# Diagonals, bias splitting and the second weight's passes at other places of the first rounds' lists

**Trace summary.** How to read it: one execution, slowest core, us unless ns; L and a number is a source line. 1 busy time by engine, 2 the same in 40 slices (tenths; PEclk the granted TensorE clock), 3 DMA queues, 4 the chain that set the end, 5 groups by cost and what they waited for, 6 DMA issues and landing times. The chain is left out here.

```text
span 400.4 us, 8099 instructions
## 1 busy us (share of the span) xinstructions
PE 292.5 (73%) x2228; PEld 247.6 (62%) x2228; DVE 356.6 (89%) x1838; ACT 272.3 (68%) x630; POOL 227.7 (57%) x376
## 2 busy tenths in 40 slices
PE   1664563596969697887969697878788787968694
PEld 0343351485848586775858485767677575858583
DVE  6997786899999999999999999999999999955673
ACT  4898755787777766857687767768585868473244
POOL 7535566756657564766767565748567676425000
PEclk9997565599999989898999989999989999976999
DMA  7583200202020200203020201102030300000001
GB/s 214 107 255 101 64 1 1 63 2 64 2 64 2 69 12 5 74 0 79 2 76 2 77 3 40 38 7 72 1 79 1 86 7 2 15 0 1 15 15 39
DMA packets 26760, 17.56 MB, mean 44 GB/s; under 512 B 3621, under 2 KB 26713, under 8 KB 26716
## 3 DMA queue, kind: packets, MB, share of 16 engines
q1 hardware_dynamic: 26716, 17.05, 15.9%
HBM read 14.95 MB, written 2.10 MB: 43 GB/s over the span
## 5 line engine op out<-in xcount | busy, mean ns | idle before, releaser
L1219 DVE MATCH_REPLACE8 wk<-top,wk 128x154 f32<-128x154 f32 x384 | 112.7, 305 | 0.0
L1213 DVE MAX8 top<-wk 128x8 f32<-128x154 f32 x384 | 94.5, 303 | 0.0
L682 PE MATMUL ps_a<-hid,diag 128*128 128x128 f32 x648 | 87.2, 283 | 0.0
L682 PEld LDWEIGHTS ps_a<-hid,diag 128*128 128x128 f32 x648 | 81.0, 192 | 1.2 <-issue 0.2
L618 PE MATMUL ps_s<-kbd,qT 128*128 128x308 f32 x124 | 48.9, 527 | 18.9 <-ACT ex L932 14.2
L932 ACT ACTIVATE ex<-ps_s,negmax 128x154 f32<-128x154 f32 x124 | 46.5, 400 | 0.4 <-DVE negmax L1203 0.3
L467 POOL TENSOR_TENSOR z<-th,yrow 128x1024 f32<-128x1024 f32 x13 | 30.7, 2359 | 23.6 <-ACT th L1013 23.6
L618 PEld LDWEIGHTS ps_s<-kbd,qT 128*128 128x128 f32 x124 | 25.2, 226 | 29.8 <-ACT ex L932 17.8
L1219 DVE MATCH_REPLACE8 wk<-top,wt 128x154 f32<-128x154 f32 x128 | 37.1, 304 | 0.0
L637 PE MATMUL ps_b<-ident,ex 128*128 128x128 f32 x124 | 23.4, 322 | 17.4 <-POOL ex L443 17.3
L451 POOL TENSOR_TENSOR hid<-hraw,dqrow 128x1024 f32<-128x1024 f32 x15 | 35.5, 2364 | 0.7 <-ACT dqrow L1054 0.7
(11 more groups left out here) (168 smaller groups left out, 697.1 us busy)
## 6 DMA issues: line engine op xcount, KB each, us to landing
wt<-in_fside_Bx8xSxS_dram SPq DMA_DIRECT2D x15, 616.0 KB, 4.6
out_dram<-res SPq DMA_DIRECT2D x16, 128.0 KB, 4.4
xs<-in_x_dram SPq DMA_DIRECT2D x1, 1536.0 KB, 8.6
hid<-in_L_ffn_w_dram SPq DMA_DIRECT2D x1, 1024.0 KB, 8.3
hid<-in_L_ffn_w_dram SPq DMA_DIRECT2D x2, 512.0 KB, 4.7
wt<-in_fside_Bx8xSxS_dram SPq DMA_DIRECT2D x2, 308.0 KB, 3.6
xs<-in_x_dram SPq DMA_DIRECT2D x2, 128.0 KB, 3.5
ctx_main<-in_ctx_dram SPq DMA_DIRECT2D x2, 128.0 KB
```

What stands on the lines that cost most here:

```text
L682: mm = pe.matmul(y_ps(s)[:, c], diag[:, c, k], hid[:, c, ds(col + k, P)], start=False, stop=(k == 2))
L1213: found[h] = step(dve.max(top8[:, h], src[:, u, h]))
L1219: ins = dve.match_replace(wk[:, u, h], top8[:, h], src[:, u, h], KNOCKED)
```

**Old kernel.**

- time, median of 3: 406.12 us (404.32 to 408.07)
- the profiled execution: 402.21 us, its span 400.4 us
- VectorE busy: 356.6 us (89%)
- TensorE busy: 292.5 us (73%)
- ScalarE busy: 272.3 us (68%)
- POOL busy: 227.7 us (57%)
- VectorE busy in 25 to 50, 50 to 75, 75 to 100, 100 to 125 us: 20.24, 20.59, 22.70, 24.70 us
- granted TensorE clock in the same stretches: 0.71, 0.57, 0.91, 1.00
- VectorE waiting for a weight's mean, 2 times: 0.9 us

**Task.**

```python
scores = einsum('bhqd,bhkd->bhqk', qh, kh)               # q = layernorm(x), 8 heads of 32
probs = softmax(scores) * (rank(attention_weight) < 32)   # the 32 largest of 154
probs = probs / (sum(probs) + 1e-5)
out = layernorm(probs @ vh) * gamma + beta
x = x + tanh(g_xattn) * out
h = bit_linear(layernorm(x), w1)     # w: round(w / mean|w|) in -1, 0, 1; x: 8 bit by its row's largest
h = silu(depthwise_conv1d(h, conv_w, conv_b))    # 3 taps along the sequence, 1024 channels
x = x + tanh(g_ffn) * bit_linear(h, w2)
```

**Modification.** Six places in the lists: the diagonals go from rounds 1 and 2 to rounds 0 and 1, ahead of the round's small steps; `bias_rest` goes from the end of rounds 1 and 2 on POOL to just before or behind `rescale_hid`; `bias_cast` from their end on ScalarE to just ahead of the second `copy_exT`; `weights_abs(1)`, its sum on TensorE and its scale on VectorE go to later places, in round 2; `values(1)` goes to round 2; and the bias rows are loaded ahead of the rows of x and the second weight. TensorE waits for `values` of its own batch alone.

```diff
--- before.py
+++ after.py
@@ -349,13 +349,13 @@
                     sp.dma_start(vrem[SLOT * j:SLOT * j + REM, b, :, j, 0:DH],
                                  ctx_in[b, P:S2].rearrange("k (g h d) -> k g h d", g=G, h=HG)[:, :, j]
                                  ).then_inc(vrem_loaded, 16)
+            sp.wait_ge(cb_zero, 1)
+            for q in BROWS:
+                sp.dma_start(cbrow[q:q + 1], conv_b.rearrange("(a n) -> a n", a=1)).then_inc(cb_loaded, 16)
             sp.dma_start(xs[:, 2:4], x_rows[:, 2:4]).then_inc(x_loaded[2], 16)
             for c in range(DC):
                 sp.dma_start(wstage[1][:, 4 * c:4 * c + 4], w2[c * P:c * P + P].rearrange("p (q m) -> p q m", m=D)
                              ).then_inc(w2_loaded, 16)
-            sp.wait_ge(cb_zero, 1)
-            for q in BROWS:
-                sp.dma_start(cbrow[q:q + 1], conv_b.rearrange("(a n) -> a n", a=1)).then_inc(cb_loaded, 16)
             sp.dma_start(xs[:, 4:NT], x_rows[:, 4:NT]).then_inc(x_loaded[3], 16)
 
             def one(i, u):
@@ -525,8 +525,13 @@
                 v, t, s, f = 1 - u, i - 1, i - 2, i + 1
                 if live(t):
                     keep_top(t, v)
+                if i == 1:
+                    diagonals(1)
+                    bias_rest(0)
                 if live(s):
                     rescale_hid(s)
+                if i == 2:
+                    bias_rest(1)
                 if live(i - LAG_OUT - 1):
                     add_output(i - LAG_OUT - 1, v)
                 if live(f):
@@ -536,12 +541,11 @@
                 if live(f):
                     make_rstd(f, 0)
                     shift(f)
-                if i in (1, 2):
-                    diagonals(i - 1)
                 if i == -1:
                     values(0)
                 if i == 0:
                     parameters()
+                    diagonals(0)
                 if live(t):
                     make_rstd(t, 1)
                     make_shift(t, 1)
@@ -552,9 +556,7 @@
                     make_rstd(t, 2)
                     make_shift(t, 2)
                     scale_diagonal(t)
-                if i in (1, 2):
-                    bias_rest(i - 1)
-                if i == 1:
+                if i == 2:
                     values(1)
 
             def drain():
@@ -587,8 +589,7 @@
             def weights_sum(k):
                 pe.wait_ge(wabs_done, k + 1)
                 if k:
-                    pe.wait_ge(o_used, 1)
-                    pe.wait_ge(kT_copied, HG * B * G)
+                    pe.wait_ge(o_used, 2)
                 pe.matmul(ps_o[:, k:k + 1], ones[:], wabs[:, k:k + 1], start=True, stop=True).then_inc(wsum_done, 1)
 
             def weights_turn(k):
@@ -773,10 +774,10 @@
                     pe.wait_ge(vrem_loaded, 16 * B * HG)
                     pe.wait_ge(wscale_done, 2)
                 else:
-                    pe.wait_ge(vmain_done, B)
+                    pe.wait_ge(vmain_done, batch(t) + 1)
 
                     pe.wait_ge(o_used, t)
-                    if t == 1:
+                    if t == 2:
                         pe.wait_ge(wscale_done, 4)
                     since(pe, h2_scaled, t - LAG_OUT + 1)
                 attend(t, 0)
@@ -802,6 +803,8 @@
                         pe.wait_ge(o_used, 1)
                         keys_turn(2)
                         keys_turn(3)
+                    if i == 2:
+                        weights_sum(1)
                     if not live(s):
                         scores(f, 0)
                 if live(y):
@@ -816,8 +819,6 @@
                 if live(t) and not (peeled and t == NT - 2):
                     first_product(t)
                     scale_row(t)
-                if i == 1:
-                    weights_sum(1)
 
             def drain():
                 t = NT - 1
@@ -1094,8 +1095,10 @@
                     copy_exT(t, 0)
                 if live(s):
                     half_tanh(s)
-                if i == 3:
-                    bias_cast(2)
+                if i in (1, 2, 3):
+                    bias_cast(i - 1)
+                if i == 2:
+                    weights_abs(1)
                 if live(t):
                     copy_exT(t, 1)
                 if later:
@@ -1109,7 +1112,6 @@
                 if later:
                     front_variance(f)
                 if i == 1:
-                    weights_abs(1)
                     weights_copy(0)
                 if i == 3:
                     weights_sign(1)
@@ -1140,8 +1142,6 @@
                 if i == NT - 1:
                     half_tanh(y)
                     copy_y(y)
-                if i in (1, 2):
-                    bias_cast(i - 1)
 
             def drain():
                 t = NT - 1
@@ -1378,9 +1378,6 @@
                     dve.wait_ge(mask_done, 2 * (i - 1))
                     row_max(i, u, 0)
                 largest(0, u, range(H))
-                if i == 2:
-                    weights(1)
-                    gate_scale(1)
                 knock_out(0, u, range(H))
                 if i == 1:
                     row_max(i, u, 0)
@@ -1398,7 +1395,11 @@
                 largest(2, u, range(4, 6))
                 spread(1, a)
                 largest(2, u, range(6, 8))
-                knock_out(2, u, range(0, 4))
+                knock_out(2, u, range(0, 2))
+                if i == 2:
+                    weights(1)
+                    gate_scale(1)
+                knock_out(2, u, range(2, 4))
                 if live(s):
                     a = widest_mid(s)
                 knock_out(2, u, range(4, 5))
```

**Estimate beforehand.** VectorE was taken to bound the kernel, idling only where something else comes late. Waits of 5.6 + 3.0 - 0.3 = 8.3 us off, 1.3 given back, made 7.0 us less: 399.1 us, range 396.0 to 403.0.

**Outcome.** Change in run time: -1.5%.

The changed kernel takes 398.75 us (median of 4 runs, 397.55 to 399.73) beside 405.22 us for the kernel before (median of 4, 402.52 to 408.07): ratio 0.985, 95% interval 0.9801 to 0.9898.

What follows compares the result with a forecast made beforehand.

Steps and rivals of the forecast that it cites:

- The waits for the row with the attention added go: First rounds, VectorE's L1227 on POOL's L477: 5.6 us of waits, those of rounds 1 and 2 shrinking to some tenths.
- The cast and the splitting of the bias cost nothing in round 1: POOL, round 1: cast-and-split ends about 0.7 us after the old start of mean_root, which the exponentials still cover.
- The waits for scores go (3.0 us): First rounds, VectorE's L1203 on L618: 3.0 us of waits go once bias splitting stands behind the masking.
- Given back in round 2: Round 2: attention result 0.8 us late for VectorE, and the second weight's scale waits perhaps 0.5 us more.
- The sum of 7.0 us: Whole kernel: 8.3 us taken off less 1.3 us given back is 7.0 us, or 399.1 us.
- What VectorE's waits lose, the end loses: Every round: its end follows VectorE's list, so time lost from VectorE's waits is lost from the end.
- The strongest way to slower: Round 2: second weight's late sum holds copy and normalised row, VectorE waits some 10 us, 408 us; slower by over 1% 0.04.

**Why the prediction was right in its sum, and which steps of it failed.**

The prediction was 399.1 us, faster; measured 398.75 us. The kernel before had taken 406.12 us when the prediction was made and took 405.22 us with one more run, so 7.0 us less were forecast and 6.5 us less measured. **The main cause:** in rounds 1 and 2 one-time work on POOL and ScalarE stood ahead of the step for which VectorE, the busiest engine, waited (2.83 and 2.58 us for the row with the attention added). With this work moved to where those engines idled, VectorE waited 0.17 us in round 1 and not at all in round 2. By the start of round 4 VectorE was 6.37 us ahead. The mechanism was right for these two waits, which are 5.2 of the 6.37 us; the other terms missed, and that the sum came out so close is in part luck.

- *The waits for the row with the attention added go, both for the diagonals' and the weight's sum's sake.* Right: 5.6 to 0.3 us over the first 130 us. And both moves are needed. With the diagonals alone moved, round 2 began 0.71 us sooner, with the second weight's passes alone 0.01 us later, with both 2.64 us sooner. Two chains, POOL's and ScalarE's, met ahead of one wait; with the diagonals out of POOL's, ScalarE's had only 0.85 us of idle time to give. The times agree: the ratios to the kernel before were 0.9963 (0.9923 to 1.0003), 1.0009 and, with both, 0.9868.
- *The cast and the splitting of the bias cost nothing in round 1.* Right: the step on POOL behind them started 0.6 us later (foretold 0.7), ScalarE's exponentials covered it, and the wait behind was still 0.17 us.
- *The waits for scores go (3.0 us).* **This step failed.** They shrank from 1.17 and 1.86 to 0.97 and 1.00 us. The masking on POOL did start sooner, 1.3 us into round 2 instead of 3.9, but then TensorE's own work was the limit. In rounds 2 and 3 of the changed kernel its granted clock was 0.66 and 0.79 of the full 2.4 GHz, and the matmuls ahead of these waits ran at 1.2 GHz: the sixteen of the first product took 1.89 us and the four for the scores 2.4. The prediction had left the clock out. With extra matmuls put on TensorE in rounds 1 and 2 the granted clock of the same two stretches was 0.84 and 0.95 and the two waits fell to 0.20 us and none, as the first product took 1.07 us in round 2 and the score matmuls 1.30 us in round 3. The Trainium skill says in "TensorE: Matmul & The Clock Gate", Part 1, that "the default state is throttled, and activity releases the throttle". The trace agrees with that in these two rounds, where more matmuls in the idle places raised the granted clock. It does not in a later round of the same execution, where by its rows TensorE was busy without a gap from 286 to 297 us and the granted clock was 0.50 all the while.
- *Given back in round 2: 0.8 us for the late attention result and some 0.5 us for the weight's scale.* **This step failed too.** VectorE did not wait for the attention result in round 2, where it had just waited 0.97 us for scores; with that wait down to 0.20 us, in the kernel with the extra matmuls, it waited 0.16 us. In round 3 the result was 0.55 us late. The wait for the scale fell from 0.64 to 0.19 us.
- *The sum of 7.0 us.* It came near since the two misses partly cancel by the start of round 4: 2.0 us too much had been taken off for the scores, and about 1.2 us too much given back. That is luck, not a sum of right terms.
- *What VectorE's waits lose, the end loses.* Only in part in the two profiled executions. From round 4 on a round took 21.28 us where TensorE's granted clock was 1.00 and 22.2 to 22.7 us where it was 0.92. Of rounds 4 to 14 the kernel before had five of the longer kind and the changed one six, and the lead of 6.37 us shrank to 4.66 us by the start of round 15. The 6.5 us between the medians hold such gains and losses too.
- *The strongest way to slower* (the late sum holds up the normalised row by some 10 us) did not happen: the second rounding pass ended when that row's factor was ready, and VectorE waited 0.21 us for the row.
- *The bias part.* Without it and the move of the second batch's values, the other two parts left VectorE waiting 2.28 and 2.08 us for scores, against 0.97 and 1.00 in the full change. Alone the bias part was worth 1.90 us by the start of round 4 in the trace, but 1.1% (0.7 to 1.6%) by the times, with medians 3.3 us apart. Why the times show more stays open. That the bias rows are loaded ahead of the second weight was not tried by itself; nor was the move of the second batch's values.

That the change gained by giving TensorE a higher clock is excluded: with the same extra matmuls in both, the kernel before took 405.35 us and the changed one 397.53 us.

**What to carry to other kernels.**

Read each wait of the busiest engine back through every engine that feeds it, and note how much idle time the next-slowest chain has there: that slack (0.85 us here, of which 0.71 us reached the next round) is about all that moving one piece of work is worth, until the piece on the other chain is moved as well. One-time work belongs into the idle time ahead of such a chain, even if it starts a later step some tenths of a microsecond late. Before counting a wait as gone, price the steps behind it at the clock that TensorE is granted in that stretch.

**What the runs showed of the hardware.**

- In both kernels a round from the fourth on took 21.27 to 21.29 us where TensorE's granted clock was 1.00 and 22.2 to 22.7 us where it was 0.92, though VectorE is the busiest engine. The changed kernel's round 4 took 22.70 us at 0.92, its round 5 21.28 us at 1.00. The long rounds lay at other places in the two traces: rounds 6, 7, 8, 10 and 13 of the kernel before, rounds 4, 6, 9, 12, 13 and 14 of the changed one.
- Executions of one kernel differ in their mean granted clock, and in their time with it. The kernel before took 400.1 to 402.5 us in those with a mean granted clock of 0.913 to 0.915, and 402.3 to 411.6 us in others at 0.877 to 0.903. That spread is larger than most of the single changes tried here, so the trace of the early rounds tells more of them than three timed runs.
- The clock can eat a gain of the lists. With the diagonals alone moved, TensorE stayed at 1.2 GHz until 87 us, and there six convolution matmuls took 1.59 us where the kernel before took 0.88, and 2.30 us of lead at the start of round 3 were a lag of 0.79 us at the start of round 4.
- POOL's splitting and diagonals took the same time wherever they stood, 2.12 to 2.14 us and 2.75 to 2.76 us, beside a VectorE that was searching most of the while.
